# Whole-image stores and a shifted load order on the transfer queue of a binary convolution block

**Trace summary.** One profiled execution on the slowest core, in us unless ns is written; L12 is line 12 of the kernel. 1 busy time (PEld: TensorE's weight loads), 2 busy tenths in 40 slices (PEclk: granted clock), 3 DMA queues, 4 the chain that ended last, 5 costly groups with the idle time before them and its releaser, 6 DMA issues.

```text
span 527.2 us, 6683 instructions
## 1 busy us (share of the span) xinstructions
PE 482.8 (92%) x2313; PEld 405.3 (77%) x2313; DVE 479.1 (91%) x533; ACT 460.9 (87%) x260; POOL 357.9 (68%) x338
## 2 busy tenths in 40 slices
PE   0089999999999999999999998999999999998993
PEld 0078888888888787878878787887878788787882
DVE  1678999999999999999999998999999998998765
ACT  5899999999998989899898998989899998988620
POOL 1158767777788666668866667876666787666790
PEclk9999999999999999999999999999999999999998
DMA  8999996999999999999999999999999999996556
GB/s 299 426 426 422 369 392 256 398 396 424 424 422 405 422 430 416 426 404 426 422 420 430 406 427 412 413 407 422 426 411 428 406 427 419 418 402 259 244 225 263
DMA packets 28400, 206.54 MB, mean 392 GB/s; under 512 B 3664, under 2 KB 3664, under 8 KB 20176
## 3 DMA queue, kind: packets, MB, share of 16 engines
q1 hardware_dynamic: 27792, 206.12, 95.1%
q10 hardware_dynamic: 576, 0.00, 0.1%
HBM read 103.35 MB, written 102.76 MB: 391 GB/s over the span
## 4 chain that ended last, share of the span: by engine, by line
DVE 38%; DMA 34%; PE 12%; issue 7%; SPq 3%; ACT 3%; POOL 2%; DVEq 1%; ACTq 0%
DMA xt<-in_x_dram 34%; DVE tuples L431 12%; DVE xt L469 11%; PE conv L358 11%; DVE pk L453 7%; DVE xt L461 6%; SPq L166 2%; PE conv L367 1%; ACT s L302 1%; POOL xt L249 1%; SPq L176 1%; DVEq L67 1%; ACT bot L311 1%; ACT junk L290 1%; ACT junk L295 1%
## 5 line engine op out<-in xcount | busy, mean ns | idle before, releaser
L358 PE MATMUL conv<-pk,wT 128*128 128x448 f32 x2016 | 456.5, 380 | 17.3 <-DVE pk L453 9.1
L358 PEld LDWEIGHTS conv<-pk,wT 128*128 128x128 f32 x2016 | 377.6, 189 | 67.7 <-issue 21.8
L249 POOL TENSOR_SCALAR xt<-xt,xscale,xbias 128x1568 f32<-128x1568 f32 x128 | 213.5, 1683 | 121.8 <-DVE pk L453 118.4
L302 ACT ACTIVATE s<-xt,group 128x3136 fp8e4<-128x3136 f32 x64 | 182.8, 2905 | 5.6 <-DVE group L446 5.1
L431 DVE BATCH_NORM_STATS2 tuples<-xt 128x6 f32<-128x448 f32 x224 | 120.2, 609 | 16.7 <-DMA xt<-in_x_dram 16.7
L461 DVE SCALAR_TENSOR_TENSOR xt<-conv,oscale,xt 128x1792 f32<-128x1792 f32 x64 | 116.4, 1819 | 10.3 <-PE conv L367 10.1
L469 DVE SCALAR_TENSOR_TENSOR xt<-bot,oscale,xt 128x1792 f32<-128x1792 f16 x64 | 120.8, 1887 | 0.0
L453 DVE SCALAR_TENSOR_TENSOR pk<-s 128x1568 fp32r<-128x1568 fp8e4 x64 | 114.2, 1786 | 2.1 <-ACT s L302 2.1
L311 ACT ACTIVATE bot<-conv 128x1792 f16<-128x1792 f32 x64 | 93.8, 1466 | 24.1 <-PE conv L358 24.0
L290 ACT ACTIVATE junk<-xt 128x3136 fp8e4<-128x3136 f32 x32 | 90.3, 2821 | 23.2 <-DMA xt<-in_x_dram 21.7
L295 ACT ACTIVATE junk<-xt,chan 128x3136 fp8e4<-128x3136 f32 x32 | 93.0, 2905 | 0.0
(11 more groups left out here) (38 smaller groups left out, 38.3 us busy)
## 6 DMA issues: line engine op xcount, KB each, us to landing
xt<-in_x_dram SPq DMA_DIRECT2D x64, 1568.0 KB, 17.1
out_dram<-xt SPq DMA_DIRECT2D x64, 896.0 KB, 10.5
out_dram<-xt SPq DMA_DIRECT2D x64, 672.0 KB, 11.9
xt<-in_L_conv_weight_dram SPq DMA_DIRECT2D x1, 576.0 KB, 4.8
bn<-in_L_conv_gamma_dram ACTq DMA_DIRECT2D x1, 0.5 KB, 5.0
bn<-in_L_conv_beta_dram ACTq DMA_DIRECT2D x1, 0.5 KB, 9.0
bn<-in_L_conv_bn_mean_dram ACTq DMA_DIRECT2D x1, 0.5 KB, 12.3
bn<-in_L_conv_bn_var_dram ACTq DMA_DIRECT2D x1, 0.5 KB, 15.7
```

The lines of the kernel that those rows point to most:

```text
L249: pool.tensor_scalar(part, part, xscale[:, h:h + 1], xbias[:, h:h + 1], ALU.mult, ALU.add)\
L302: act.activation(s[:, h, :, :].rearrange("c h w -> c (h w)"), xt[n % NB][:, h, :], ACT.Sign, saturate=False, scale=-1.0, bias=group[n % 2] ...
L358: last = pe.matmul(conv[:, c, 0:CHUNK], wT[:, t, :], pk[n % 2][:, c * ROWS + ky:(c + 1) * ROWS + ky, kx:kx + W], start=(t == 0), stop=(t = ...
```

**Old kernel.**

| what | before |
|---|---|
| median of three runs | 528.69 us (528.31 to 529.19) |
| the profiled execution: its time, its span | 529.01 us, 527.2 us |
| PE, DVE, ACT, POOL busy | 482.8, 479.1, 460.9, 357.9 us (92%, 91%, 87%, 68%) |
| transfers on the SP queue: bytes, share of 16 DMA engines | 206.12 MB, 95.1% of the span |
| image load, 1568 KB: median from issue to landing | 17.1 us (64 of them) |
| group stores, 896 and 672 KB: median from issue to landing | 10.5 and 11.9 us (64 each) |
| mean rate; the second slice of 40 (13 to 26 us), only loads | 392 GB/s; 426 GB/s |

**Computes.**

```python
# x: (64, 128, 56, 56) float32; weight: (128, 128, 3, 3)
def layer(x):
    g = gn(x)                      # group norm: 32 groups of 4 channels, statistics over 4 x 56 x 56
    out = sign(g)                  # the forward value of binary_activation
    out = conv3x3(out, mean(abs(w)) * sign(w), padding=1)
    inv = gamma * rsqrt(var + 1e-5)
    out = out * inv + (beta - mean * inv)
    return x + (out + g)           # both residuals
```

**Modification.** An image of any pair but the last is stored in one transfer, once both its groups are finished. A batch on the SP queue is now the four stores of pairs n and n + 1 followed by the four loads of pairs n + 6 and n + 7, with n odd, so a load of pair n + 7 waits for the store issued just before in the same batch. The last pair is stored in groups, as before. The counts that the semaphores are waited for follow from this.

```diff
-                    sp.wait_ge(stored[b][h], 16 * G * (n // NB))
+                    sp.wait_ge(stored[b][h], 16 * (n // NB))
...
-            def store_first(n, g):
+
+            def store_first(n):
+                sp.wait_ge(top_done, G * (n + 1))
+                sp.dma_start(out_v[2 * n], xt[n % NB][:, 0, :]).then_inc(stored[n % NB][0], 16)
+
+            def store_second(n):
+                sp.wait_ge(bot_done, G * (n + 1))
+                sp.dma_start(out_v[2 * n + 1], xt[n % NB][:, 1, :]).then_inc(stored[n % NB][1], 16)
+
+            def store_group(n, g):
                 lo, hi = GR[g][0] * CHUNK, GR[g][1] * CHUNK
                 sp.wait_ge(top_done, G * n + g + 1)
                 sp.dma_start(out_v[2 * n, :, lo:hi], xt[n % NB][:, 0, lo:hi]).then_inc(stored[n % NB][0], 16)
-
-            def store_second(n, g):
-                lo, hi = GR[g][0] * CHUNK, GR[g][1] * CHUNK
                 sp.wait_ge(bot_done, G * n + g + 1)
                 sp.dma_start(out_v[2 * n + 1, :, lo:hi], xt[n % NB][:, 1, lo:hi]).then_inc(stored[n % NB][1], 16)
...
-            for n in range(0, P + 2, 2):
+            for n in range(-1, P - 1, 2):
                 for m in (n, n + 1):
-                    if there(m - 1):
-                        store_first(m - 1, 1)
-                        store_second(m - 1, 1)
-                    if there(m):
-                        store_first(m, 0)
-                        store_second(m, 0)
-                for m in (n + NB - 1, n + NB):
+                    if 0 <= m < P - 1:
+                        store_first(m)
+                        store_second(m)
+                for m in (n + NB, n + NB + 1):
                     if NB <= m < P:
                         load(m, 0)
                         load(m, 1)
+            for g in range(G):
+                store_group(P - 1, g)
...
-                    sp.wait_ge(stored[b][h], 16 * G * ((P - 1 - b) // NB + 1))
+                    uses = (P - 1 - b) // NB + 1
+                    sp.wait_ge(stored[b][h], 16 * (uses + (G - 1 if b == (P - 1) % NB else 0)))
```

**Forecast.** The prediction took DMA transfers as the limit mid-kernel and compute's pace as bounding the gain near 10 us. From 528.7 us, 6 us for earlier loads gave 522.7; with 1.5 us possible from rate, it said 521.5, range 517.0 to 528.0 us.

**After the run.** Change in run time: -1.7%.

The changed kernel takes 519.32 us (median of 4 runs, 519.19 to 520.06) against 528.74 us for the kernel before on the same chip: a ratio of 0.9825, with a 95% interval of 0.9808 to 0.9842, or 9.4 us. The profiled execution took 519.42 us, with a span of 517.7 us.

A forecast was written before the change was run, and what follows sets the result against it.

The forecast's parts named there:

- The transfers are the limit: Middle of the kernel, 200 to 300 us: DMA engines always busy at 419 GB/s, PE losing 3 us in 100.
- Compute at its own pace for some six batches longer: Batches of loads: compute keeps its own pace some six batches longer, 0.98 us lost in each, until the transfers catch up.
- Compute's pace as the bound, near 10 us: Whole kernel: compute's own pace bounds the gain near 10 us.
- The earlier loads: SP queue, every batch: loads go out 5.8 us earlier, with 1.84 MB or 4.4 us less ahead; 6 us gained.
- Later stores cost little: Stores: DMA engines have idle time early (0.76 busy, 75 to 95 us); later, load 7's pair and an older store feed them.
- The rate: Ten batches of 30.65 us: whole-image stores could lift the rate half a per cent, 1.5 us more.
- The feared loss: SP queue: loads waiting for a just-issued store block it, costing 1 us a batch more than saved; 534 us; slower 0.12.

**Why the prediction was right in direction and 2.2 us too careful.**

The forecast was 521.5 us, in a range of 517.0 to 528.0, from the DMA engines as the limit, loads that come 5.8 us earlier and have 1.84 MB less ahead of them, and compute's own pace as the bound. Its two terms, 6 us for the loads and 1.5 us for a higher rate, make 521.2 us. The kernel took 519.3 us. The mechanism was right, but that the number came so near is in part luck: the order was worth 4.6 us more than forecast, and the lateness of the stores, put at nothing, cost 4.6 us.

**The main cause is the order on the queue: the loads stand, and are issued, ahead of the stores of the next pair's first group.** With this order alone, and every image still stored in two transfers, the kernel took 518.4 us against 529.0, which is 10.6 us: no less than the gain of the full change (9.4 us), and not told apart from it by the intervals of the two ratios.

**The transfers are the limit: right.** From 200 to 300 us the DMA engines were busy all the time at 419 GB/s before, and PE lost 3 us in 100. With the new order PE loses nothing there.

**Compute at its own pace for some six batches longer: about right.** Before, the chain of waits goes through a load in every batch from 151 us on. In the changed kernel no transfer of a batch is on it until 292 us, and with the order alone none until 352 us. In batches of 29.67 us, compute's pace, that is 4.8 and 6.8 batches later.

**Compute's pace as the bound, near 10 us: right.** From 120 to 430 us PE lost 7.0 us before, 1.1 us in the changed kernel and 0.4 us with the order alone. So the order by itself already takes nearly all that can be had there, and the higher rate of the larger stores finds little left to win.

**The earlier loads: right, but put down as one amount of 6 us where there are two.** The prediction gave the 5.8 us of earlier issue and the 4.4 us of fewer bytes ahead as two views of the same gain. With group stores they add. With the loads put ahead of that group's stores but issued no earlier, the kernel gained 4.1 us; with the earlier issue too, 10.6 us. The earlier issue counts because the DMA engines otherwise have idle time between 60 and 95 us, which the loads then fill: 12.8 MB moved there, against 10.8 MB with the loads issued no earlier. As the engines are busy from 120 to 430 us (share 1.01), a byte moved in that stretch is a lead that is kept. With whole-image stores the two do not add: with the loads issued as late as before, 5.3 us later than in the changed kernel, the kernel took 520.0 us, only 0.7 us more, because the larger stores ahead of the loads keep the engines busy meanwhile (share 0.99 from 84 to 90 us).

**"Later stores cost little": this step failed.** It was argued from the DMA engines' idle time early, as if idle time made lateness free. Idle engines are where it costs. Holding the first group of an image back until the second is finished, with both still stored in transfers of the same sizes, cost 4.6 us (523.1 us against 518.4). From 78 to 82 us of the changed kernel the DMA engines stand still, as its window shows (share 0.00, 0 GB/s), while PE is busy throughout:

```profile
78.00:82.00 4.00, 4.00 (x21) 3.28 (x20) 3.97 (x8) 4.00 (x2) 4.00 (x3) 1.00 0.00 0
```

With the first three pairs stored in groups and the rest whole, the kernel moved 352 GB/s from 75 to 95 us in place of 277, but 378 and 418 in place of 413 and 428 from there to 200 us, and took 519.3 us as well: the idle time came later. That no time was won does not prove it, since compute's pace left only about 1 us to win.

**The rate: the term was mis-sized.** The prediction allowed half a per cent, 1.5 us, for whole-image stores. From 200 to 300 us the rate rose from 419 to 428 GB/s, 2.1%. The new order with group stores shows 425, then 423 from 300 to 400 us; two transfers per image at the time and place of the whole ones show 423. So about half of the rise belongs to the order and about half to the size. The size was worth 3.7 us (523.1 us with two transfers, 519.3 with one), at 62 transfers fewer, which is 0.06 us for each of them; a small part of it is loads that first went out 1.5 us later with two transfers.

The Trainium skill ("DMA: Bandwidth & Descriptors", "Measured") advises batches of at least 1 MiB, and its table, for loads issued by GpSimd, has 341 GB/s for a transfer of 1 MB and 425 for one of 16 MB. The direction agrees with these runs, where 896 and 672 KB against 1568 KB made the difference; the size does not carry over to a full queue, where the smaller transfers still ran at 423 GB/s.

**The sum, from the runs:** order 10.6 us, holding back -4.6 us, larger stores 3.7 us; 9.7 us against 9.4 measured. Each amount is the step from one run to the next, so that they add up is no test of them. The larger stores do not quite pay for their own lateness; the 0.9 us between the order alone and the full change lie within the intervals of the two ratios.

**The feared loss did not come.** Loads that wait for a store issued in the same batch block the queue for up to 12.87 us, but the DMA engines stay busy meanwhile (share 1.01 from 200 to 300 us). From 292 us on, though, this block does stand on the chain of waits, three times: a store behind the held load goes out, takes 21.6 to 21.9 us to land, and the next load then takes 15.0 to 15.2 us. From 295 to 448 us a batch takes 30.56 us, and PE loses 1.5 us.

**Left open** is why the order alone raises the rate by 4 to 6 GB/s. The trace of before shows a thin stretch in the batch near 231 us.

```profile
231.00:233.00 2.00, 2.00 (x12) 1.78 (x11) 1.97 (x5) 2.00 (x2) 2.00 (x2) 1.00 0.92 332
```

In the same 2 us the order alone moves 431 GB/s. Such stretches are most of the difference: of the 310 slices of 1 us from 120 to 430 us, 24 moved under 380 GB/s before, 11 with the order alone, 9 with the loads put ahead but issued no earlier, and none in the changed kernel. What these slices lack to 420 GB/s is 1.7 MB before and 0.6 MB in each of the two kernels with the loads put ahead; the difference of 1.0 MB in 310 us is 3.4 GB/s of the rise. What makes a slice thin, no run isolates.

**What to carry to other kernels.**

Where one queue carries loads and stores and the DMA engines are the limit, order it by what is needed next: a load that compute will wait for goes ahead of a store that nobody waits for. Count the bytes that each order leaves ahead of that load, and the bytes moved before the engines become busy for good; both are leads that last as long as the transfers are the limit. Once compute no longer waits, a higher rate wins nothing more. Merging two stores into one may raise the rate, but it holds the first half back, and the engines stand idle where the holding back begins.

**What the hardware showed that was not expected.**

Loads and stores together reach the rate of loads alone: 428 GB/s in the middle of the changed kernel, against 425 and 428 in its second and third slice of 40, where only loads run. And a longer landing time did not mean a slower kernel: with the order alone the 896 KB stores landed a median of 15.7 us after issue instead of 10.5, and the 672 KB stores 14.8 us instead of 11.9, and the chain waited for only four of these 128 stores, all after 351 us.
